# Three attention fronts: the first two projection jobs placed one step earlier in the row loop

### What is the reference?

```python
x = x + _L0_attn_a_ref(_layernorm(x, axis=-1), ...)   # A
    Q = _multilora(x, ids, Wq, Aq, Bq)
    K = _multilora(x, ids, Wk, Ak, Bk)
    Q, K = (_rope(Q), _rope(K))
    scores = jnp.einsum('bhqd,bhkd->bhqk', Q, K) / jnp.sqrt(jnp.asarray(D_KV, x.dtype))
...
x = x + _L0_attn_b_ref(_layernorm(x, axis=-1), ...)   # B
    logf = jax.nn.log_sigmoid((x @ Wf.T + bf).astype(jnp.float32))
    c = jnp.cumsum(logf, axis=1).transpose(0, 2, 1)
    scores = scores + c[:, :, :, None] - c[:, :, None, :]
...
x = x + _L1_attn_a_ref(_layernorm(x, axis=-1), ...)   # C
    qkv = x @ W_qkv + b_qkv
```

### What was edited?

The hook for early work opens at step 7 of the row loop instead of step 8, on TensorE and ScalarE. It no longer holds two projections alone, but lists per step: without rotation both projections with all their casts and rests; with rotation the two projections, their copies and their rotations, while the casts and rests of these two jobs stand together after the loop. At each step this work comes ahead of the transpose and the copy-out of that step. In B the gate scores and the gate logs now stand right after the row loop, ahead of the remaining jobs. In A the banks of the jobs are reordered so that the first two rotations go to banks 0 and 1, which the transposes (banks 4 and 5) don't use; the wait for all transposed tiles moves from rotation 0 to rotation 2.

```diff
-            def pe(pe, next_job=lambda pe, i: None, late=None):
+            def pe(pe, next_job=lambda pe, i: None, late=None, jobs_from=TILES):
...
-                    if norms and t >= TILES:
-                        next_job(pe, t - TILES)
+                    if norms and t >= jobs_from:
+                        next_job(pe, t - jobs_from)
                     if norms and t >= lag:
                         turn(t - lag)
...
-                    if norms and t >= TILES:
-                        next_job(act, t - TILES)
+                    if norms and t >= jobs_from:
+                        next_job(act, t - jobs_from)
                     if norms and t >= lag:
                         keep_out(t - lag)
...
-            late = 1 if rope else 0
-            PE_JOBS, ACT_JOBS = [], []
-            for n in range(len(JOBS) + 2 + 2 * late):
-                PE_JOBS += [("qk", n), ("rot", n - 1), ("rest0", n - 1 - late), ("rest1", n - 2 - late)]
+            if rope:
+                PE_EARLY = [[("qk", 0)], [("qk", 1), ("rot", 0)], [("rot", 1)], []]
+                ACT_EARLY = [[("copy", 0)], [("copy", 1)], [], []]
+                PE_JOBS = [("rest0", 0), ("rest0", 1), ("qk", 2), ("rest1", 0), ("rest1", 1)]
+                ACT_JOBS = [("high", 0), ("high", 1), ("mid", 0), ("mid", 1), ("copy", 2), ("low", 0), ("low", 1)]
+            else:
+                PE_EARLY = [[("qk", 0)], [("qk", 1)], [("rest0", 0), ("rest0", 1)], [("rest1", 0), ("rest1", 1)]]
+                ACT_EARLY = [[("high", 0)], [("high", 1)], [("mid", 0), ("mid", 1)], [("low", 0), ("low", 1)]]
+                PE_JOBS, ACT_JOBS = [], []
+            for n in range(3 if rope else 2, len(JOBS) + 4):
                 if rope:
-                    ACT_JOBS += [("mid", n - 3), ("low", n - 4), ("high", n - 2), ("copy", n)]
+                    pe_step = [("qk", n), ("rot", n - 1), ("rest0", n - 2), ("rest1", n - 3)]
+                    act_step = [("mid", n - 3), ("low", n - 4), ("high", n - 2), ("copy", n)]
                 else:
-                    ACT_JOBS += [("high", n), ("mid", n - 1), ("low", n - 2)]
-            PE_JOBS, ACT_JOBS = ([(what, n) for what, n in a if 0 <= n < len(JOBS)] for a in (PE_JOBS, ACT_JOBS))
+                    pe_step = [("qk", n), ("rest0", n - 1), ("rest1", n - 2)]
+                    act_step = [("high", n), ("mid", n - 1), ("low", n - 2)]
+                PE_JOBS += [(what, m) for what, m in pe_step if 2 <= m < len(JOBS)]
+                ACT_JOBS += [(what, m) for what, m in act_step if 2 <= m < len(JOBS)]
...
-            job_banks, early_banks = ((4, 5, 0, 1), (2, 3)) if rope else ((2, 3, 4, 5), (0, 1))
+            job_banks, early_banks = ((0, 1, 4, 5), (2, 3)) if rope else ((2, 3, 4, 5), (0, 1))
...
+            def rotate(pe, n):
+
+                pe.wait_ge(f_ready, n + 1)
+                if n == 2:
+                    before.wait_turned(pe, TILES)
...
+                if gates:
+                    gate_scores()
+                for what, n in PE_JOBS:
+                    pe_step(pe, what, n)
+                    if (what, n) == ("rest1", FIRST - 1) and gates:
+                        gate_carry()
...
-                for i in range(skip, len(ACT_JOBS)):
-                    act_project(act, i)
-                    if ACT_JOBS[i] == ("low", 1) and gates:
-                        gate_logs()
+                if gates:
+                    gate_logs()
+                for what, n in ACT_JOBS:
+                    ACT_STEPS[what](act, n)
...
-        EARLY_JOBS = 2
+        JOBS_FROM = TILES - 1
...
-                    (r2 if ffn else r1).pe(pe, lambda pe, i: att.pe_project(pe, i) if i < EARLY_JOBS else None)
-                    att.pe(pe, EARLY_JOBS)
+                    (r2 if ffn else r1).pe(pe, att.pe_early, jobs_from=JOBS_FROM)
+                    att.pe(pe)
...
-                    (r2 if ffn else r1).act(act, lambda act, i: att.act_project(act, i) if i < EARLY_JOBS else None)
-                    att.act(act, EARLY_JOBS)
+                    (r2 if ffn else r1).act(act, att.act_early, jobs_from=JOBS_FROM)
+                    att.act(act)
```

More of the change, by code:

```diff
@@ L664, in dve, with act @@
                         keep_rest(t - lag)
-            def act(act, next_job=lambda act, i: None, late=None):
+            def act(act, next_job=lambda act, i: None, late=None, jobs_from=TILES):
                 def keep_in(t):
@@ L1021, in plan @@
             pl.JOBS, pl.FIRST, pl.START, pl.p1_bank, pl.p1_before = JOBS, FIRST, START, p1_bank, p1_before
+            pl.PE_EARLY, pl.ACT_EARLY = PE_EARLY, ACT_EARLY
             pl.PE_JOBS, pl.ACT_JOBS, pl.FRONT, pl.job_bank = PE_JOBS, ACT_JOBS, FRONT, lambda n: job_banks[n % 4]
@@ L1271, in attention, with rest, pe_step, pe_early @@
             ACT_STEPS = {"copy": copy_out, "high": cast_high, "mid": cast_mid, "low": cast_low}
[L1273 to L1277, removed]
+            def rotate(pe, n):
+                pe.wait_ge(f_ready, n + 1)
+                if n == 2:
+                    before.wait_turned(pe, TILES)
+                if n >= 4:
+                    pe.wait_ge(cast3, n - 3)
+                pe.matmul(ps[:, job_bank(n), :], rot[:], f[:, n % 2], start=True, stop=True).then_inc(r_ready, 1)
+            def rest(pe, n, part):
+                pe.wait_ge((cast1, cast2)[part], n + 1)
+                pe.matmul(ps[:, job_bank(n), :], minus_idb[:], pt[n][:, part], start=False, stop=True,
+                          skip_group_check=True).then_inc((rem1, rem2)[part], 1)
+            def pe_step(pe, what, n):
+                if what == "qk":
+                    pe_project(pe, n)
+                elif what == "rot":
+                    rotate(pe, n)
+                else:
+                    rest(pe, n, 0 if what == "rest0" else 1)
+            def pe_early(pe, i):
+                for what, n in pl.PE_EARLY[i]:
+                    pe_step(pe, what, n)
+            def act_early(act, i):
+                for what, n in pl.ACT_EARLY[i]:
+                    ACT_STEPS[what](act, n)
+            def pe(pe):
                 n1, n_blocks, n2 = [0], [0], [0]
@@ L1398, in gate_carry @@
                     pe.matmul(ps[:, V + 1, 0:1], carry[:], g_cum[:, 255:256], start=True, stop=True).then_inc(carried, 1)
[L1400 to L1413, removed]
                 def token_values(t):
@@ L1469, in pe, with act @@
                 turn_out(groups - 1, 1)
-            def act(act, skip):
+            def act(act):
                 n2 = [0]
@@ L1658, in attention @@
             st = Stage()
-            st.sp, st.pool, st.pe_project, st.act_project, st.pe, st.act = sp, pool, pe_project, act_project, pe, act
+            st.sp, st.pool, st.pe_early, st.act_early, st.pe, st.act = sp, pool, pe_early, act_early, pe, act
             st.dve = dve
             return st
-        EARLY_JOBS = 2
+        JOBS_FROM = TILES - 1
         def attention_segment(name, first_rows, d, w, ffn=False, row=None, **kw):
```

### What did one profiled run look like?

One profiled execution on the slowest core, in us unless ns is written; L12 is line 12 of the kernel. 1 busy time (PEld: TensorE's weight loads), 2 busy tenths in 40 slices (PEclk: granted clock), 3 DMA queues, 4 the chain that ended last, 5 costly groups with the idle time before them and its releaser, 6 DMA issues. The chain is left out here.

```text
span 2038.7 us, 33175 instructions
## 1 busy us (share of the span) xinstructions
PE 1752.5 (86%) x12188; PEld 962.5 (47%) x12196; DVE 1377.5 (68%) x2953; ACT 1052.1 (52%) x1843; POOL 263.2 (13%) x393
## 2 busy tenths in 40 slices
PE   7777998989998898987776898988999899898777
PEld 5543436634333663436562343753443376343646
DVE  5847845378895538838775783538888464883876
ACT  5343673426667442666353366443666744366534
POOL 0311120000000000224142022000000000022414
PEclk9868999979999997998887899997999999799888
DMA  7017201221100118000012710122110012600010
GB/s 227 16 55 137 31 2 44 52 84 40 28 16 2 44 49 140 2 2 1 1 50 73 126 16 2 44 64 80 39 29 9 2 44 77 113 2 1 1 26 27
DMA packets 60669, 91.59 MB, mean 45 GB/s; under 512 B 12724, under 2 KB 46564, under 8 KB 59748
## 3 DMA queue, kind: packets, MB, share of 16 engines
q1 hardware_dynamic: 60504, 89.42, 18.5%
HBM read 65.04 MB, written 23.56 MB: 43 GB/s over the span
## 5 line engine op out<-in xcount | busy, mean ns | idle before, releaser
L1540 DVE TENSOR_REDUCE mx<-ps 128x1 f32<-128x512 f32 (+4 forms) x1248 | 731.8, 643 | 136.8 <-PE ps L1314 111.8
L1518 ACT ACTIVATE probs<-ps 128x1024 f32<-128x1024 f32 (+3 forms) x640 | 492.5, 823 | 360.9 <-PE ps L1335 260.8
L1308 PE MATMUL ps<-arena_k,arena_q 61*128 61x512 bf16 (+7 forms) x1536 | 420.0, 348 | 25.6 <-DVE mx L1540 17.0
L1335 PE MATMUL ps<-arena_q,arena_k 99*128 99x512 bf16 (+7 forms) x1536 | 346.6, 333 | 26.9 <-ACT probs L1518 9.4
L1308 PEld LDWEIGHTS ps<-arena_k,arena_q 96*128 96x128 bf16 (+1 forms) x1536 | 127.5, 99 | 322.9 <-DVE mx L1540 232.3
L1368 PE MATMUL ps<-probs,v_aug 128*9 128x512 f32 (+7 forms) x2560 | 272.4, 499 | 1.6 <-ACT u_sb L1506 1.3
L1314 PE MATMUL ps<-masks 64*128 64x128 bf16 (+5 forms) x1120 | 191.0, 240 | 0.0
L1335 PEld LDWEIGHTS ps<-arena_q,arena_k 99*128 99x128 bf16 (+1 forms) x1536 | 115.8, 96 | 138.9 <-ACT probs L1518 61.8
L675 ACT ACTIVATE sd<-var 128x1 f32<-128x1 f32 x144 | 29.2, 203 | 231.1 <-DVE var L628 231.1
L1229 POOL TENSOR_SCALAR_AFFINE_SELECT probs<-probs 128x256 f32<-128x256 f32 x160 | 65.1, 412 | 454.3 <-ACT probs L1518 453.0
L1580 DVE RECIPROCAL rec<-ps 128x16 f32<-128x16 f32 x64 | 16.1, 251 | 156.9 <-PE ps L1377 156.9
(11 more groups left out here) (190 smaller groups left out, 2985.3 us busy)
## 6 DMA issues: line engine op xcount, KB each, us to landing
parts_scratch<-arena_q SPq DMA_DIRECT2D x30, 384.0 KB, 4.1
arena_q<-parts_scratch SPq DMA_DIRECT2D x72, 128.0 KB, 8.1
wL_lo<-wlo_scratch SPq DMA_DIRECT2D x4, 2144.0 KB, 7.9
parts_scratch<-attn_tok SPq DMA_DIRECT2D x12, 384.0 KB, 3.0
arena_k<-parts_scratch SPq DMA_DIRECT2D x12, 384.0 KB, 7.2
wA<-in_wA SPq DMA_DIRECT2D x3, 1024.0 KB, 7.8
arena_q<-parts_scratch SPq DMA_DIRECT2D x48, 64.0 KB, 2.8
arena_k<-parts_scratch SPq DMA_DIRECT2D x12, 256.0 KB, 9.0
```

The costliest lines, as they stand in the source:

```text
L1308: mm = pe.matmul(bank[:, h, :], aug_q[r0:r0 + rows1, s, t // 4, slot + h, t % 4 * P:(t % 4 + 1) * P], aug_k[r0:r0 + rows1, s, half, slot + ...
L1335: return pe.matmul(ps[:, bank + a, 0:N], aug_k[r0:r0 + rows2, s, j // 4, slot, j % 4 * P:(j % 4 + 1) * P], aug_q[r0:r0 + rows2, s, c, slot ...
L1518: act.activation(prob(i)[:, :, 0:N], ps[:, b:b + 2, 0:N], ACT.Exp, scale=scale).then_inc(exp_done, 1)
L1540: dve.tensor_reduce(mx[:, g % 2, half, t, h0:h0 + per], ps[:, bank, 0:per * n].rearrange("p (h n) -> p h n", h=per), AX, ALU.max).then_inc ...
```

### What were the times without the change?

| | us |
|---|---|
| time, median of three runs | 2037.86 (2036.68 to 2045.26) |
| the profiled execution's own time | 2040.47 |
| its span | 2038.7 |
| TensorE matmuls busy | 1752.5 (86%) |
| VectorE busy | 1377.5 (68%) |
| ScalarE busy | 1052.1 (52%) |
| GpSimd busy | 263.2 (13%) |
| mean granted TensorE clock | 0.928 |

### What did the forecast say?

It took TensorE to bound the fronts of A and C and the gate load B's first scores; 2 x (1.3 + 1.9 - 1.1) = 4 us slower gave 2041 us, range 2034 to 2048.

### Faster or slower?

The kernel needs nearly the same time, 0.36% more.

| | before | after |
|---|---|---|
| time, median of 17 runs each, taken in turn | 2041.68 us | 2047.58 us |
| lowest and highest | 2036.68 to 2045.26 | 2041.57 to 2059.31 |
| ratio of after to before | | 1.0036, 95% interval 1.0024 to 1.0048 |
| the profiled execution: own time, span | 2040.47, 2038.7 | 2043.97, 2042.2 |
| mean granted TensorE clock of it | 0.928 | 0.932 |

The kernel became slower by 0.36%, some 7 us, and its times spread twice as wide. The profiled execution of after is one of its quicker ones.

The account below looks back on a forecast made before the run.

Parts of the forecast that it names:

- its own sum: Fronts of A, B and C, two batch rows: 2 x (1.3 + 1.9 - 1.1) = 4 us slower.
- A's order: Front of A: projection 2 waits behind two first rests, near 1102.7; saved rests and rotation return 1.2 us; loses about 1.3 us.
- A's clock: Front of A: no term for a lower granted clock; TensorE taken as packed to the end of the front.
- C's casts ahead of the last copy-out: Front of C: last copy-out behind six casts, projection 2 near 748.1; rests return 0.6 to 0.9; loses about 1.9 us.
- B's gain of 1.1 us a row: Front of B: first scores wait for the gate load; store chain and gate logs come sooner, gaining about 1.1 us.

### Why was the prediction right in its direction and wrong in its size?

The prediction was 2041 us, 3 us above the 2037.86 it started from (its own sum, 4 us, would make it 2042); measured were 7 us more than the runs of before taken in turn (ratio 1.0036). The main cause: the new order puts casts, rests (the matmuls that subtract a cast part) and gate work ahead of what the front waits for, so that TensorE stops where it did not stop before, or at a worse place; a stop costs itself and, in some executions, microseconds at half clock behind it. The number that shows that this order is the cause: with A's projection 2 put ahead of the two first rests, and the later casts, the rests and the gate work of B and C put back behind the row loop, the kernel took 0.9992 of the time before (0.9980 to 1.0005), while the sooner step, the new banks and the early rotations all stayed in. How the loss divides between the stops and the clock was not tested apart; by the traced rows the clock is 1.0 us of A's 2.4 a row and 0.6 of C's 2.35, and of B's 1.8 only 0.4 had been lost when its scores began. Times below are counted from the start of VectorE's statistics of the last tile of a row.

- **A's order, forecast at 1.3 us a row: right.** Over the rows with the new order the value projections began on average 34.8 us after the last tile's statistics, against 32.4 with the old one. Less the time lost to the clock (3.25 and 2.2) that is 31.5 against 30.2, 1.3 us. The mechanism holds only in part, though. The forecast put the delay down to projection 2 standing behind the two first rests; with projection 2 ahead of them 31.2 us are left, so these rests account for 0.3 of the 1.3 us. The last copy-out ended at 8.3 to 9.6 us, and at 9.1 to 9.9 with projection 2 first, instead of 6.7 to 8.1, since the transposes now queue behind the early projections and rotations. That this makes up the other 1.0 us is not shown.
- **A's clock, not in the sum: the first failed step.** The sum counted TensorE's stand ahead of the two rests as a delay and took the projections behind it at the 1.88 us of the rows before. In 5 of 8 rows with the new order the granted clock was 0.5 for about 3 us after those stops, 1.0 and 0.8 us with one short matmul between them (in one such row the next four matmuls took 2.77 us); it was so in none of the 4 rows with the old order and none of the 4 with projection 2 first. On average the clock took 1.0 us more a row (3.25 less 2.2). With the change in A alone the kernel took 1.0019 of the time before, 3.9 us, where 2.6 were forecast. The late first rise of the clock in A is not the change's doing: it shows with the old order too (3.0 us lost in one row).
- **C's casts ahead of the last copy-out, forecast at 1.9 us a row: right at full clock.** The first score block came 1.75 us later (24.67 against 22.92 us). But in 3 of the 8 rows that have this order the clock was halved at TensorE's stop ahead of projection 2, which cost another 1.5 to 1.7 us, so that the mean is 2.35. With the later casts and rests back behind the loop the loss was 0.5 us.
- **B's gain of 1.1 us a row: wrong, the second failed step and the larger one.** The scores wait for the load of the gates, and the prediction held that this load comes sooner, since the first stores and the gate logs do. The first load of the parts was issued 15.0 to 15.7 us after the last tile's statistics in every kernel that issues the fills of the constant rows first, whether the store went out at 6.1, at 9.5 or at 10.0. With the fills issued behind the stores the load came at 10.4 us, so it was the fills that held it; but then the gates, stored behind the fills, came late, and the scores began at 29.7 us instead of 28.1 and 28.3. The gates gained nothing either: VectorE's scan of their logs began at 12.3 us instead of 15.7, but its next step waits for TensorE's carry matmul, which came at 17.3 us against 16.9 before, and the gates' store, issued behind those loads, went out at 21.6 us against 21.3. TensorE's earlier finish therefore became a longer wait, 3.10 us instead of 1.32.
- **B's stop in a worse place.** Before, TensorE stopped for 2 us for the gate logs, and the half clock behind that stop fell into projections whose end the scores did not wait for: it began 17 us after the last tile's statistics in all 8 rows with the old place of the gate work. Now the stop is right ahead of the scores, and the half clock falls into them, 27 to 29 us after those statistics in all 8 rows with the new place. In one of them the granted clock was 0.58 for the first 4 us of the scores, and the exponentials of the two profiled rows began at 63.6 and 63.9 us, against 61.8 and 62.1. That is 1.8 us lost a row where 1.1 were to be gained: 2.9 us off the forecast, against 1.1 in A and 0.5 in C.
- **What the sum leaves.** With 2.4 us in A, 1.8 in B and 2.35 in C on average (22.92 to 25.27), two rows each, the fronts lost 13 us, and the time rose by 7 of them. In the two profiles the first exponentials of the six fronts came 10.9 us later in all, the part ahead of the first front was 2.1 us shorter, and the stages behind the exponentials 5.3, although no instruction in them was moved. One such stage, from the last copy of B's output to the last tile's statistics in C, takes 73.3 us in one row and 74.6 in the other with either kernel. Over the whole execution the clock was hardly lower either: the mean granted clock was 0.9274 in the 17 runs of after and 0.9276 in 29 runs of before. With A's projection 2 first and the casts, rests and gate work of B and C put back, the fronts lost 0.8 us a row less in A, 2.0 in B and 1.8 in C, 9 us in all, and 9 us is also what the time fell by between the two ratios. But 4 us were left in the fronts, most of them in A (the values still came 1.65 us a row later than with the old order), and the time does not show them. How much of these differences is chance and how much a return of the loss in later stages stays open; so does what decides in which rows the clock falls.

The Trainium skill, page "TensorE: Matmul & The Clock Gate", Part 1, "What's actually happening", says that a monitor sets the array's clock to one of two rates by how busy it has recently been. The traces agree in the two rates: away from a change the granted clock is 1.00 or 0.50, that is 2.4 or 1.2 GHz.

### What carries over to other kernels?

Work that is pulled forward into the tail of a loop should not stand ahead of what the next stage waits for: here each cast of 0.6 us on ScalarE ahead of C's last copy-out was paid by TensorE. When an order is changed, count the new stops of TensorE and look at the granted clock behind each, in several rows; one profile can miss it. Before a store is hurried, see what was issued ahead of it in its queue, and whether its reader's time moves with it at all: here the scores waited for the gates, whose store stood behind loads that the fills held, and whose values needed a matmul that had stayed where it was.

### What had not been expected of the hardware

- Two stops of 1.0 and 0.8 us, with one short matmul between them, were followed by half clock in 5 rows of 8, and in none of the 8 rows of A without these two stops. (In four of the five that matmul left no record, only its weight load, and the trace shows one stop of 2.2 us.) The prediction had looked at such gaps only as delays.
- The 17 runs of before lie within 8.6 us, the 17 of after within 17.7, and the four slowest of these had a mean granted clock of 0.922 to 0.927, the four quickest 0.929 to 0.932. That fits falls of the clock that come in some executions and not in others; it does not show where in the kernel they came, since one execution of each kernel was traced.
- In B, a few constant rows filled by DMA (832 KB, six transfers issued in 2 us) held up the transfer issued next: the store's load came 9.3 us behind it (388.52 to 397.80), against 5.65 before and 4.4 in C after the change (746.44 to 750.80).
